# Row fetches of a graph kernel: SP takes one chunk of every eighth unit and ScalarE none

## The chip, the cores and the metric

One core of a Trainium2 chip. The metric is the time of one execution on the device in microseconds (us); lower is better. The engines are TensorE (PE; its weight loads are shown as PEld), VectorE (DVE), ScalarE (ACT), GpSimd (POOL) and SyncE (SP). SP, ACT and POOL can start transfers (DMAs) on queues of their own; "SPq" and "ACTq" in the rows are the queues of SP and ACT.

## The reference

A graph of 12,500 nodes with 128 float32 features each and 200,000 edges (source, destination, type 0 to 3, weight), sorted by destination. Two blocks follow one another; the first holds two layers, each of which sums over the edges:

```
h = relu(layernorm(x))
# _rgcn_conv, twice: (W1, root1, b1), relu, then (W2, root2, b2)
ew = (edge_weight - min) / (max - min + 1e-8)
m = sum over r of (edge_type == r) * (h[src] @ W[r]) * ew
out = segment_sum(m, dst) + h @ root + bias
x = x + out
h = relu(layernorm(x))
x = x + segment_sum(edge_weight * h[src], dst) @ W.T + b
```

So there are three sums over all edges, and each needs, for every edge, one row of 128 numbers (512 bytes) of a table that is picked by the edge's source node.

## The kernel before, in words

**Rounds, units, chunks.** The three sums are rounds 0, 1 and 2 (`r` in the code). Round 0 reads the normalised nodes (`table0`), round 1 a table with one row per node and type (`table1`, written by round 0), round 2 the normalised nodes after the first block (`table2`, written by round 1). The edges of a round are cut into 1,563 chunks of 128 edges (`C`), 4 chunks to a group and 16 chunks (`UC`) to a unit: 98 units (`NU`), the last with 11 chunks. Everything is unrolled over the units. A round's table must be stored whole before the next round reads it.

**Gathers.** POOL brings the rows of a chunk with one indirect DMA, which takes 128 row numbers from `idx` and puts one row into each of 128 partitions of a slot of `rows` (L557 to 560). The buffers hold four units (`RING`). POOL's order is written out in `gather_unit` (L562): for each unit it waits for the unit's row numbers (`s_idx`, made by VectorE once TensorE is done with the unit four before), and at the second chunk of each group for TensorE to have begun the group two before (`paced`, L289; `LEAD`). The first four units of round 0 are gathered from the input `x` itself.

**Chunks fetched otherwise.** Chunk 12 (`SK`) of some units is not gathered by POOL but fetched row by row, with 128 plain copies of 512 bytes each (`is_single`, L237):

- SP takes every fourth unit (`by_sp`, L233: the units 3, 7, 11, ..., without unit 3 of round 0) into the two buffers of `spare`. `single_rows` (L481) loads eight addresses (`OB`) from a list in on-chip memory into registers and issues eight copies, and so on; `singles` (L505) spreads a chunk over four units, 32 rows in each, and the last part is issued in the unit two before the one that uses it. SP does this between its other work, in program order: storing the tables (L425, L440), loading `h_rows` and `x_rows`, and storing the result (L466).
- ACT takes every eighth unit of rounds 1 and 2 (`by_act`, L241: the units 9, 17, ..., 89) into `spare_a`. `act_rows` (L777) issues 16 rows per unit, after the unit's activations.

The addresses are byte offsets, worked out once by VectorE during the setup (L1193 to 1203) from lists that SP loads (L407 to 413).

**Use.** TensorE takes each chunk as it lands. It waits for the chunk's semaphore (`wait_rows`, L262), then multiplies the 128 rows with a window matrix that VectorE has made (0 or the edge's weight), which sums them by destination: L975 in round 0 (192 columns), L1016 in rounds 1 and 2 (48 columns). `chunk_rows` (L281) says which buffer a chunk lies in. VectorE adds the sums to the accumulator (L1223), and per unit one tile of 128 nodes is finished by TensorE, ACT and VectorE and stored by SP. Before the units begin, VectorE and TensorE turn the edge lists and test whether the fast path may be used (`narrow`); only that path is taken here.

```python
def by_sp(r, u):
    return u % SE == SE - 1 and (r > 0 or u >= SE)
def by_act(r, u):
    return r > 0 and u % AE == 1 and AE < u < AO * AE
def is_single(r, u, k=SK):
    return k == SK and (by_sp(r, u) or by_act(r, u))
...
# gather_unit, POOL
    if paced(r, u, k):
        eng.wait_ge(s_begun, u * UG + k // CG + (r * NG + 1 - LEAD))
    if not is_single(r, u, k):
        gather(table, v * UC + k, rows_signal(u, k))
```

Of the kernel before, what the change touches and what calls it, by code (L numbers as in the profile page):

```python
# [4 lines left out]
P = 128  # L5
# [8 lines left out]
EARLY = 6  # L14
OB = 8
SE = 4
AE = 8
LEAD = 2
# [5 lines left out]
def build(nc, x, src, dst, etype, weight, W1, root1, b1, W2, root2, b2, W3, b3, out):  # L24
# [16 lines left out]
    NO = NU // SE  # L41
    AO = NU // AE
    last_units = NU - (NI - 1) * RING
# [25 lines left out]
    with ctx:  # L69
        def sb(name, shape, dt=fp32):  # L70
            return ctx.enter_context(nc.sbuf_tensor(name, shape, dt))

        def sem(name):
            return ctx.enter_context(nc.semaphore(name))
# [15 lines left out]
        single_src, single_type = sb("single_src", [NO, P], i32), sb("single_type", [NO, P], i32)  # L90
        spare_a = sb("spare_a", [P, 2, D])
        act_src, act_type = sb("act_src", [AO, P], i32), sb("act_type", [AO, P], i32)
        act_at = [sb(f"act_at{r}", [AO, P], i32) for r in range(2)]
        single_at = [sb(f"single_at{r}", [NO, P], i32) for r in range(3)]
# [68 lines left out]
        s_single_list = sem("s_single_list")  # L163
        s_by_act = [sem(f"s_by_act{b}") for b in range(2)]
        s_idx_part, s_agg_part = sem("s_idx_part"), sem("s_agg_part")
# [67 lines left out]
        def by_sp(r, u):  # L233

            return u % SE == SE - 1 and (r > 0 or u >= SE)

        def is_single(r, u, k=SK):  # L237

            return k == SK and (by_sp(r, u) or by_act(r, u))

        def by_act(r, u):  # L241

            return r > 0 and u % AE == 1 and AE < u < AO * AE

        def act_number(r, u):

            return (r - 1) * (AO - 1) + u // AE - 1

# [13 lines left out]
        def wait_rows(eng, r, u, k):  # L262

            if u == NU - 1:
                eng.wait_ge(s_tail[k], 16 * (r + 1))
            elif is_single(r, u, k) and by_act(r, u):
                n = act_number(r, u)
                eng.wait_ge(s_by_act[n % 2], 16 * P * (n // 2 + 1))
            elif is_single(r, u, k):
                n = single_number(r, u // SE)  # L270
                so_far = len(range(n, single_number(r, 0 if r else 1) - 1, -2))
                eng.wait_ge(s_single[r][n % 2], 16 * P * so_far)
            elif k == SK:
                eng.wait_ge(rows_signal(u, k), single_gathers(r, u))
            elif k % CG < CG - 1:
                v = u % RING
                per_round = NI if v < last_units - 1 else NI - 1
                both = 2 if k % CG == CG - 2 else 1
                eng.wait_ge(s_row[v * UG + k // CG][k % CG], 16 * both * (r * per_round + u // RING + 1))

        def chunk_rows(r, u, k):  # L281

            if is_single(r, u, k) and by_act(r, u):
                return spare_a[:, act_number(r, u) % 2, :]
            if is_single(r, u, k):
                return single_buffer(single_number(r, u // SE))
            return rows[:, u % RING * UC + k, :]
# [65 lines left out]
        def _(eng):  # L353
# [54 lines left out]
            for to, arr in ((single_src, src), (single_type, etype)):  # L408
                eng.dma_start(to[:, :], arr[0:last].rearrange("(j c e) -> j c e", c=SE * UC, e=P)[:, (SE - 1) * UC + SK, :]
                              ).then_inc(s_single_list, 16)  # L410
            for to, arr in ((act_src, src), (act_type, etype)):
                eng.dma_start(to[:, :], arr[0:AO * AE * UC * P].rearrange("(j c e) -> j c e", c=AE * UC, e=P)[:, UC + SK, :]
                              ).then_inc(s_single_list, 16)

            for b in range(NB):
# [65 lines left out]
            def single_rows(r, j, lo, hi):  # L481

                n = single_number(r, j)
                if lo == 0:
                    if n == 0:
                        eng.wait_ge(s_single_at, 7)
                    elif n > 1:
                        r0, j0 = divmod(n - 1, NO)
                        u = j0 * SE + SE - 1
                        if r0 == 0:  # L490
                            eng.wait_ge(s_half, 2 * u + 2)
                        else:
                            eng.wait_ge(s_agg, (r0 - 1) * NU + u + 1)
# [124 lines left out]
        def _(eng):  # L618
# [157 lines left out]

            def act_rows(r, u):  # L777

                j, part = divmod(u + AE - 1, AE)
                if not 0 < j < AO:  # L780
                    return
                n = act_number(r, j * AE + 1)
                if part == 0:
                    if j == 1:
                        eng.wait_ge(s_single_at, 7)
                        for s in range(2):
                            eng.wait_ge(s_stored[s], stored_by(r, s, 0))
                    if n > 1:
                        r0, j0 = divmod(n - 2, AO - 1)
                        eng.wait_ge(s_agg, r0 * NU + (j0 + 1) * AE + 2)  # L790
                table = in_bytes[r]
                for p in range(part * P // AE, (part + 1) * P // AE, OB):
                    found = nc.values_load_multi_w_load_instructions(
                        act_at[r - 1][j:j + 1, p:p + OB], engines=(mybir.EngineType.Activation,), min_val=0,
                        max_val=table.shape[1] - row_bytes,
                        skip_runtime_bounds_check_because="the lists name nodes of the graph alone")[1]
                    for k in range(OB):
                        eng.dma_start(spare_a[p + k:p + k + 1, n % 2, :].bitcast(mybir.dt.uint8),
                                      table[0:1, bass.ds(found[k], row_bytes)]).then_inc(s_by_act[n % 2], 16)

            def fast(r):

                def unit(i, v):
# [3 lines left out]
                    if not first(u, 1):  # L807
                        eng.wait_ge(s_acc, u * UG + (r * NG + UG) if not isinstance(u, int) else r * NG + min(u * UG + UG, NG))
                        prep(r, u - 1, (v - 1) % 2)
                    act_rows(r, u)  # L810
                units(unit)
# [258 lines left out]
        def _(eng):  # L1070
# [117 lines left out]
            def clear_rest():  # L1188
# [3 lines left out]

            eng.wait_ge(s_single_list, 64)  # L1193
            eng.tensor_scalar(single_at[0][:, :], single_src[:, :], float(row_bytes), None, ALU.mult).then_inc(s_single_at, 1)
            eng.tensor_scalar(single_at[2][:, :], single_src[:, :], float(2 * row_bytes), None, ALU.mult).then_inc(s_single_at, 1)
            eng.tensor_scalar(single_at[1][:, :], single_type[:, :], float(row_bytes), None, ALU.mult).then_inc(s_single_at, 1)
            eng.tensor_scalar(act_at[1][:, :], act_src[:, :], float(2 * row_bytes), None, ALU.mult).then_inc(s_single_at, 1)
            eng.tensor_scalar(act_at[0][:, :], act_type[:, :], float(row_bytes), None, ALU.mult).then_inc(s_single_at, 1)
            eng.wait_ge(s_single_at, 5)
            eng.scalar_tensor_tensor(out=act_at[0][:, :], in0=act_src[:, :], scalar=float(R * row_bytes),  # L1200
                                     in1=act_at[0][:, :], op0=ALU.mult, op1=ALU.add).then_inc(s_single_at, 1)
            eng.scalar_tensor_tensor(out=single_at[1][:, :], in0=single_src[:, :], scalar=float(R * row_bytes),
# [314 lines left out]
```

## Time and profile before

| | us |
|---|---|
| median of 3 runs (lowest, highest) | 5777.22 (5776.45, 5778.41) |
| span of the profiled execution | 5774.9 |
| busy: POOL | 4343.6 |
| busy: TensorE, matmuls | 3158.5 |
| busy: VectorE | 1415.7 |
| busy: ACT | 439.1 |

The profile shows one execution. Its span runs from the first to the last instruction; the time of a run is measured around it and is here 2.3 us longer in the median (5777.22 against 5774.9). Busy time counts an engine's own instructions; issuing DMAs is not counted for SP and ACT; for POOL, the indirect gathers are counted with the time that the profile gives them. "Idle before" is the time in which an engine stood before an instruction, and what ended it. "Issue" stands for a pause in which the engine waited for nothing that the profile shows. PEclk is the granted clock of TensorE as a share of full speed. In a row of the windows, "15.10 (x16)" is 15.10 us busy in 16 instructions; an instruction that reaches into a window is counted there.

### The profile page before, as it was taken

Reading aid. Unit: us, or ns where it says so; the run is one execution under the profiler, and the core shown is the slowest. Engines: PE = TensorE matmul, PEld = TensorE weight load, DVE = VectorE, ACT = ScalarE, POOL = GpSimd, SP = SyncE. Lnnn points to the kernel's source line nnn. Section 1 sums busy time; section 2 is a strip of 40 time slices with the busy share of each in tenths; the row PEclk is TensorE's granted clock in tenths of the full one; section 3 lists DMA queues with packets and bytes.
Section 4 is the critical chain, followed back from the end, with each engine's and each line's share of the span. In section 5 each row is a group of like instructions: output and inputs, shape, how many; then the busy total and the mean of one; then the engine's idle time right before and its main releaser. Section 6 shows DMA issues by size and latency. Waiting matters only on the chain.

```text
span 5774.9 us, 61089 instructions
## 1 busy us (share of the span) xinstructions
PE 3158.5 (55%) x11399; PEld 2521.8 (44%) x11399; DVE 1415.7 (25%) x5042; ACT 439.1 (8%) x1183; POOL 4343.6 (75%) x4604
## 2 busy tenths in 40 slices
PE   3766666666666545444444444444444445444454
PEld 2655544544555434333334443434444444444443
DVE  7433333333333222122212222211111111111111
ACT  5111111111111000000000000000000000000000
POOL 7777777777777677777777777777777777777777
PEclk7878788788877655555555555555555555555555
DMA  6222222222222222222222222222222222222222
GB/s 173 82 76 74 73 75 74 73 75 74 73 75 74 61 62 62 61 60 62 62 60 61 62 62 60 62 59 60 62 62 60 62 62 60 62 62 61 60 62 58
DMA packets 285830, 392.59 MB, mean 68 GB/s; under 512 B 92011, under 2 KB 199360, under 8 KB 285440
## 3 DMA queue, kind: packets, MB, share of 16 engines
q0 software_dynamic: 147072, 301.50, 20.0%
q1 hardware_dynamic: 132736, 85.70, 4.9%
q14 instruction: 299, 2.45, 0.1%
q8 instruction: 91, 1.49, 0.1%
q10 hardware_dynamic: 5632, 1.45, 0.1%
HBM read 336.95 MB, written 51.34 MB: 67 GB/s over the span
## 4 chain that ended last, share of the span: by engine, by line
POOL 74%; issue 24%; PE 1%; DMA 1%; DVE 0%; ACT 0%; POOLq 0%; DVEq 0%
POOL rows L558 74%; DMA rows<-table,idx 1%; PE bank L975 0%; PE bank L915 0%; PE bank L893 0%; PE bank L908 0%; PE bank L923 0%; DMA table<-st 0%; DMA table<-sums 0%; DMA st<-in_src_dram 0%; PE bank L924 0%; DVE win L1342 0%; PE bank L1016 0%; DVE acc L1223 0%; POOLq L69 0%
## 5 line engine op out<-in xcount | busy, mean ns | idle before, releaser
L558 POOL DMA_INDIRECT rows<-table,idx x4532 | 4276.9, 944 | 1402.1 <-issue 1378.0
L1016 PE MATMUL bank<-win,rows 128*128 128x48 f32 x6112 | 1816.9, 424 | 1938.7 <-DMA rows<-table,idx 1917.4
L1016 PEld LDWEIGHTS bank<-win,rows 128*128 128x128 f32 x6112 | 1474.6, 317 | 2281.5 <-DMA rows<-table,idx 2261.1
L975 PE MATMUL bank<-win,rows 128*128 128x192 f32 x3080 | 850.0, 404 | 634.9 <-DMA rows<-table,idx 490.2
L975 PEld LDWEIGHTS bank<-win,rows 128*128 128x128 f32 x3080 | 587.4, 226 | 846.9 <-DMA rows<-table,idx 670.2
L1223 DVE TENSOR_TENSOR acc<-acc,bank 128x48 f32 x1173 | 237.8, 203 | 1106.0 <-PE bank L893 956.6
L1342 DVE TENSOR_SCALAR win<-iota,key,sw_col 128x192 f32<-128x192 f32 x1563 | 501.5, 391 | 18.2 <-PE bank L908 16.2
L688 ACT ACTIVATE tile_T<-acc 128x128 f32<-128x128 f32 x196 | 60.4, 309 | 2852.5 <-DVE acc L1223 2852.5
L1285 DVE TENSOR_SCALAR idx<-src_col 128x16 int32<-128x16 int32 x98 | 18.5, 191 | 829.7 <-PE bank L1016 829.7
L893 PE MATMUL bank<-sums,W1s 128*128 128x192 f32 (+1 forms) x784 | 218.7, 445 | 0.4 <-ACT sums L736 0.4
L1372 DVE TENSOR_TENSOR bank<-bank,rel 128x384 f32<-128x384 f32 x392 | 218.6, 558 | 0.7 <-issue 0.2
L1292 DVE SCALAR_TENSOR_TENSOR idx<-src_col,type_col 128x16 int32<-128x16 int32 x98 | 18.5, 191 | 772.1 <-PE bank L1016 772.1
L893 PEld LDWEIGHTS bank<-sums,W1s 128*128 128x128 f32 x784 | 205.1, 280 | 0.9 <-ACT sums L736 0.9
L1273 DVE TENSOR_TENSOR st<-bank,x_rows 128x128 f32<-128x128 f32 x98 | 28.6, 292 | 709.3 <-PE bank L947 709.3
L1094 DVE BATCH_NORM_STATS2 stats<-bank 128x6 f32<-128x128 f32 x98 | 29.2, 299 | 677.9 <-PE bank L945 677.9
L915 PE MATMUL bank<-W2s,tile_T 128*128 128x512 f32 x194 | 147.9, 858 | 0.0
L1376 DVE TENSOR_TENSOR win<-bank,w_col 128x384 f32<-128x384 f32 x196 | 109.0, 556 | 6.8
L1376 DVE TENSOR_TENSOR win<-bank,sw_col 128x384 f32<-128x384 f32 x196 | 109.0, 556 | 6.8
L623 ACT ACTIVATE std<-mv,eps 128x1 f32<-128x1 f32 (+3 forms) x127 | 37.2, 293 | 822.3 <-DVE mv L1100 822.3
L701 ACT ACTIVATE acc<-bank,b2s 128x128 f32<-128x128 f32 x98 | 36.0, 367 | 740.8 <-PE bank L924 740.8
L736 ACT ACTIVATE sums<-bank 128x384 f32<-128x384 f32 x196 | 85.6, 495 | 5.6 <-PE bank L975 5.6
L678 ACT ACTIVATE hT<-bank 128x128 f32<-128x128 f32 x98 | 27.2, 277 | 756.6 <-PE bank L901 756.6
(123 smaller groups left out, 1235.4 us busy)
## 6 DMA issues: line engine op xcount, KB each, us to landing
spare<-table SPq DMA_DIRECT2D x9088, 0.5 KB
rows<-table,idx POOLq DMA_INDIRECT x4532, 2.5
spare_a<-table ACTq DMA_DIRECT2D x2816, 0.5 KB
table<-st SPq DMA_DIRECT2D x146, 256.0 KB, 2.4
x_rows<-table SPq DMA_DIRECT2D x49, 128.0 KB
x_rows<-in_x_dram SPq DMA_DIRECT2D x48, 128.0 KB
h_rows<-table SPq DMA_DIRECT2D x48, 128.0 KB, 2.3
out_dram<-st SPq DMA_DIRECT2D x48, 128.0 KB, 2.1
```

Of the source, the lines that this page charges most:

```text
L558: eng.indirect_dma_start(out=rows[:, slot, :], out_offset=None, in_=table[:, :], in_offset=bass.IndirectOffsetOnAxis(ap=idx[:, slot:slot + ...
L623: eng.activation(std[:, p, 0:n], mv[:, p, 0:n, 1], ACT.Sqrt, bias=eps[:, 0:1]).then_inc(s_std, 1)
L688: eng.activation(tile_T[:, s, :], columns(t), ACT.Copy).then_inc(s_prep, 1)
L736: eng.activation(sums[:, v % 2, 2 * h:2 * h + w, :].rearrange("p g w -> p (g w)"), half_ps[v % 2 * 2 + h][:, 0:w * RW], ACT.Copy).then_inc ...
L893: ins = eng.matmul(mix_ps[:, 0:w], W1s[:, k, :], rhs(k), start=(k == 0), stop=(k == R - 1))
L915: eng.matmul(wide_of(t)[:, :], inner_of(t, s), W2s[:, :, :].rearrange("p r d -> p (r d)"), start=True, stop=True).then_inc(s_fin, 1)
L975: ins = eng.matmul(half_ps[v % 2 * 2 + h][:, q % 2 * RW:(q % 2 + 1) * RW], chunk_rows(0, u, q * CG + k), wide[:, v % 2, q * CG + k, :], st ...
L1016: ins = eng.matmul(agg_of(u, v, q)[:, q * W:(q + 1) * W], chunk_rows(r, u, q * CG + k), window[:, slot, :], start=(k == 0), stop=(k == n - 1))
L1223: eng.tensor_tensor(a, a, sums_ps, ALU.add).then_inc(s_acc, 1)
L1342: ins = eng.tensor_scalar(wide[:, v % 2, q * CG + k, :], iota[:, 0:RW], key0[:, bass.ds(c, 1)], sw_col[:, bass.ds(c, 1)], ALU.is_equal, AL ...
L1372: eng.tensor_tensor(match_ps[:, 0:n, :], iota_ps.unsqueeze(1).to_broadcast([P, n, W]), rel[:, bass.ds(c + lo, n)].unsqueeze(2).to_broadcas ...
L1376: eng.tensor_tensor(slots, match_ps[:, 0:n, :], wt[:, bass.ds(c + lo, n)].unsqueeze(2).to_broadcast([P, n, W]), ALU.mult).then_inc(s_windo ...
```

## The change

SP now takes every eighth unit (7, 15, 23, ..., without unit 7 of round 0) and loads sixteen addresses at a time. A chunk is thus spread over eight units, 16 rows in each. ACT fetches no rows any more; its buffers, lists, semaphores and address operations are gone. The chunks that neither fetches are gathered by POOL, in the place in its order that they have in the unit.

```diff
...
 XR = 4
 BT = 7
 EARLY = 6
-OB = 8
-SE = 4
-AE = 8
+OB = 16
+SE = 8
 LEAD = 2
 SETTLED = 12
 LN_EPS = 1e-5
...
     NU = -(-NG // UG)
     NI = -(-NU // RING)
     NO = NU // SE
-    AO = NU // AE
     last_units = NU - (NI - 1) * RING
     last_chunks = C - (NU - 1) * UC
     CT = -(-C // P)
...
         rows = sb("rows", [P, NSLOT, D])
         spare = sb("spare", [P, 2, D])
         single_src, single_type = sb("single_src", [NO, P], i32), sb("single_type", [NO, P], i32)
-        spare_a = sb("spare_a", [P, 2, D])
-        act_src, act_type = sb("act_src", [AO, P], i32), sb("act_type", [AO, P], i32)
-        act_at = [sb(f"act_at{r}", [AO, P], i32) for r in range(2)]
         single_at = [sb(f"single_at{r}", [NO, P], i32) for r in range(3)]
...
         s_single = [[sem(f"s_single{r}{b}") for b in range(2)] for r in range(3)]
         s_single_at = sem("s_single_at")
         s_single_list = sem("s_single_list")
-        s_by_act = [sem(f"s_by_act{b}") for b in range(2)]
         s_idx_part, s_agg_part = sem("s_idx_part"), sem("s_agg_part")
         s_stats, s_mv, s_std, s_rstd, s_shift, s_norm, s_tab = (
...
         def is_single(r, u, k=SK):
-            return k == SK and (by_sp(r, u) or by_act(r, u))
-
-        def by_act(r, u):
-
-            return r > 0 and u % AE == 1 and AE < u < AO * AE
-
-        def act_number(r, u):
-
-            return (r - 1) * (AO - 1) + u // AE - 1
+            return k == SK and by_sp(r, u)
         def single_number(r, j):
...
             if u == NU - 1:
                 eng.wait_ge(s_tail[k], 16 * (r + 1))
-            elif is_single(r, u, k) and by_act(r, u):
-                n = act_number(r, u)
-                eng.wait_ge(s_by_act[n % 2], 16 * P * (n // 2 + 1))
             elif is_single(r, u, k):
                 n = single_number(r, u // SE)
                 so_far = len(range(n, single_number(r, 0 if r else 1) - 1, -2))
...
         def chunk_rows(r, u, k):
-            if is_single(r, u, k) and by_act(r, u):
-                return spare_a[:, act_number(r, u) % 2, :]
             if is_single(r, u, k):
                 return single_buffer(single_number(r, u // SE))
             return rows[:, u % RING * UC + k, :]
...
             for to, arr in ((single_src, src), (single_type, etype)):
                 eng.dma_start(to[:, :], arr[0:last].rearrange("(j c e) -> j c e", c=SE * UC, e=P)[:, (SE - 1) * UC + SK, :]
                               ).then_inc(s_single_list, 16)
-            for to, arr in ((act_src, src), (act_type, etype)):
-                eng.dma_start(to[:, :], arr[0:AO * AE * UC * P].rearrange("(j c e) -> j c e", c=AE * UC, e=P)[:, UC + SK, :]
-                              ).then_inc(s_single_list, 16)
-
             for b in range(NB):
                 eng.wait_ge(s_tab, b + 1)
                 for lo, hi, n in block_parts(b):
...
                 n = single_number(r, j)
                 if lo == 0:
                     if n == 0:
-                        eng.wait_ge(s_single_at, 7)
+                        eng.wait_ge(s_single_at, 4)
                     elif n > 1:
                         r0, j0 = divmod(n - 1, NO)
                         u = j0 * SE + SE - 1
...
                 for t in range(NT - 3, NT):
                     own_out(t)
-            def act_rows(r, u):
-
-                j, part = divmod(u + AE - 1, AE)
-                if not 0 < j < AO:
-                    return
-                n = act_number(r, j * AE + 1)
-                if part == 0:
-                    if j == 1:
-                        eng.wait_ge(s_single_at, 7)
-                        for s in range(2):
-                            eng.wait_ge(s_stored[s], stored_by(r, s, 0))
-                    if n > 1:
-                        r0, j0 = divmod(n - 2, AO - 1)
-                        eng.wait_ge(s_agg, r0 * NU + (j0 + 1) * AE + 2)
-                table = in_bytes[r]
-                for p in range(part * P // AE, (part + 1) * P // AE, OB):
-                    found = nc.values_load_multi_w_load_instructions(
-                        act_at[r - 1][j:j + 1, p:p + OB], engines=(mybir.EngineType.Activation,), min_val=0,
-                        max_val=table.shape[1] - row_bytes,
-                        skip_runtime_bounds_check_because="the lists name nodes of the graph alone")[1]
-                    for k in range(OB):
-                        eng.dma_start(spare_a[p + k:p + k + 1, n % 2, :].bitcast(mybir.dt.uint8),
-                                      table[0:1, bass.ds(found[k], row_bytes)]).then_inc(s_by_act[n % 2], 16)
-
             def fast(r):
                 def unit(i, v):
...
                     if not first(u, 1):
                         eng.wait_ge(s_acc, u * UG + (r * NG + UG) if not isinstance(u, int) else r * NG + min(u * UG + UG, NG))
                         prep(r, u - 1, (v - 1) % 2)
-                    act_rows(r, u)
                 units(unit)
                 prep(r, NT - 1, (NT - 1) % 2)
                 if r == 1:
...
                 eng.wait_ge(s_tabled[1], TABLED[1])
                 eng.memset(acc[:, ZB * BT * P:ACC], 0.0).then_inc(s_zero, 1)
-            eng.wait_ge(s_single_list, 64)
+            eng.wait_ge(s_single_list, 32)
             eng.tensor_scalar(single_at[0][:, :], single_src[:, :], float(row_bytes), None, ALU.mult).then_inc(s_single_at, 1)
             eng.tensor_scalar(single_at[2][:, :], single_src[:, :], float(2 * row_bytes), None, ALU.mult).then_inc(s_single_at, 1)
             eng.tensor_scalar(single_at[1][:, :], single_type[:, :], float(row_bytes), None, ALU.mult).then_inc(s_single_at, 1)
-            eng.tensor_scalar(act_at[1][:, :], act_src[:, :], float(2 * row_bytes), None, ALU.mult).then_inc(s_single_at, 1)
-            eng.tensor_scalar(act_at[0][:, :], act_type[:, :], float(row_bytes), None, ALU.mult).then_inc(s_single_at, 1)
-            eng.wait_ge(s_single_at, 5)
-            eng.scalar_tensor_tensor(out=act_at[0][:, :], in0=act_src[:, :], scalar=float(R * row_bytes),
-                                     in1=act_at[0][:, :], op0=ALU.mult, op1=ALU.add).then_inc(s_single_at, 1)
+            eng.wait_ge(s_single_at, 3)
             eng.scalar_tensor_tensor(out=single_at[1][:, :], in0=single_src[:, :], scalar=float(R * row_bytes),
                                      in1=single_at[1][:, :], op0=ALU.mult, op1=ALU.add).then_inc(s_single_at, 1)
             eng.wait_ge(s_flag, 1)
```

## Rows read from the trace of the kernel before

**Rows 1.** The page: busy time, the chain by engine, the costliest group.

```profile
PE 3158.5 (55%) x11399; PEld 2521.8 (44%) x11399; DVE 1415.7 (25%) x5042; ACT 439.1 (8%) x1183; POOL 4343.6 (75%) x4604
...
POOL 74%; issue 24%; PE 1%; DMA 1%; DVE 0%; ACT 0%; POOLq 0%; DVEq 0%
...
L558 POOL DMA_INDIRECT rows<-table,idx x4532 | 4276.9, 944 | 1402.1 <-issue 1378.0
```

**Rows 2.** What POOL waited for: us in total, times, longest us.

```profile
POOL rows L558 <- issue: 1397.2, 4581, 0.3
POOL rows L558 <- DMA table<-sums: 12.0, 1, 12.0
POOL rows L558 <- DMA table<-st: 8.5, 1, 8.5
```

**Rows 3.** Timeline of POOL: start, length (us), operation, [idle before <-releaser].

```profile
88.12 0.94 POOL L558 DMA_INDIRECT rows<-table,idx  x1 [0.30 <-issue]
...
1930.67 0.94 POOL L558 DMA_INDIRECT rows<-table,idx  x1 [0.30 <-issue]
1943.57 0.94 POOL L558 DMA_INDIRECT rows<-table,idx  x1 [11.96 <-DMA table<-sums]
...
3850.01 0.94 POOL L558 DMA_INDIRECT rows<-table,idx  x1 [0.30 <-issue]
3859.43 0.94 POOL L558 DMA_INDIRECT rows<-table,idx  x1 [8.47 <-DMA table<-st]
...
5765.93 0.94 POOL L558 DMA_INDIRECT rows<-table,idx  x1 [0.30 <-issue]
```

**Rows 4.** What TensorE waited for, columns as in rows 2.

```profile
PE bank L1016 <- DMA rows<-table,idx: 1917.4, 1773, 7.9
```

**Rows 5.** Windows of rounds 0 and 1; the first line names the columns.

```profile
core 0: us, PE busy (x) PEld busy (x) DVE busy (x) ACT busy (x) POOL busy (x), PEclk, DMA share, GB/s
0.00:1943.57 1943.57, 1270.87 (x4853) 977.42 (x4853) 710.15 (x2609) 305.07 (x791) 1460.29 (x1548) 0.81 0.30 82
1943.57:3859.43 1915.86, 942.55 (x3225) 760.26 (x3224) 394.83 (x1464) 103.86 (x294) 1441.56 (x1529) 0.50 0.23 61
```

**Rows 6.** Windows: units 10, 11, 96 of round 0; 8, 9, 96 of round 1.

```profile
206.90:226.87 19.97, 13.79 (x54) 10.63 (x52) 7.51 (x28) 2.29 (x6) 15.07 (x16) 0.83 0.33 93
226.87:245.60 18.73, 11.59 (x44) 8.88 (x45) 4.91 (x19) 2.29 (x6) 14.16 (x15) 0.82 0.29 83
1898.21:1918.19 19.98, 14.62 (x54) 11.96 (x53) 7.22 (x26) 2.29 (x6) 15.10 (x17) 0.75 0.27 72
2100.90:2120.87 19.97, 9.89 (x33) 7.82 (x33) 4.01 (x15) 1.06 (x3) 15.10 (x16) 0.50 0.21 55
2120.87:2139.59 18.72, 9.25 (x33) 7.72 (x33) 4.06 (x15) 1.06 (x3) 14.14 (x15) 0.50 0.25 68
...
3817.56:3837.53 19.97, 9.71 (x33) 7.82 (x33) 1.95 (x10) 1.06 (x3) 15.09 (x16) 0.50 0.20 53
```

**Rows 7.** The DMA view: queues (packets, MB, share), issues (count, KB).

```profile
q0 software_dynamic: 147072, 301.50, 20.0%
q1 hardware_dynamic: 132736, 85.70, 4.9%
...
spare<-table SPq DMA_DIRECT2D x9088, 0.5 KB
...
spare_a<-table ACTq DMA_DIRECT2D x2816, 0.5 KB
```

**Rows 8.** Timeline of SP's queue: one part of 32 copies in round 0.

```profile
224.45 0.38 SPq L428 DMA_DIRECT2D table<-st  x1
...
225.94 13.23 SPq L502 DMA_DIRECT2D spare<-table  x32
```

**Rows 9.** What SP's queue and what ACT waited for, columns as in rows 2.

```profile
SPq L471 <- DVE st L1273: 514.8, 46, 39.0
...
ACT tile_T L688 <- DVE acc L1223: 2852.5, 194, 47.0
```

## The prediction

> **What bounds the kernel now.** I read the page first. GpSimd (POOL) is busy for 75% of the span, more than any other engine, and the chain of work that ended last is 74% POOL line 558 and 24% "issue"; line 558 is the indirect gather [rows 1]. Its idle time is nearly all "issue", the pause that an engine makes between two instructions when it waits for nothing. The list of POOL's waits says so per instruction: 4,581 pauses of at most 0.3 us hold 1,397 us [rows 2]. Of the 1,402.1 us of idle time before the gathers from the table only 1,402.1 - 1,378.0 = 24.1 us are real waits [rows 1], and 20.5 of these are the two changes of round [rows 2].
>
> So the time should be the number of gathers times one interval. From the timeline: round 0 has 1,476 gathers from the table, the first at 88.12 and the last at 1930.67, so the interval is 1842.55 / 1,475 = 1.2492 us. Rounds 1 and 2 have 1,528 each: (3850.01 - 1943.57) / 1,527 = 1.2485 and (5765.93 - 3859.43) / 1,527 = 1.2485 [rows 3]. The three counts make the 4,532 of the page.
>
> Everything else waits for the gathers. TensorE's longest wait is for the gathered rows, 1,917 us in rounds 1 and 2 [rows 4]. In round 1 it is busy for 943 of 1,916 us at a granted clock of 0.50, the lower of its two levels (1.2 of 2.4 GHz), and still waits; in round 0 it is busy for 1,271 of 1,944 us at a mean of 0.81 [rows 5].
>
> **What one gather is worth where the change acts.** A unit has 16 chunks of 128 edges. Where SP or ScalarE (ACT) fetches chunk 12, POOL issues 15 gathers. Single units in the windows show it directly: in round 1, unit 8 (16 gathers) lasts 19.97 us and unit 9 (ACT's) 18.72; in round 0, unit 10 (16 gathers) lasts 19.97 and unit 11 (SP's) 18.73 [rows 6]. A chunk taken off POOL saves 1.24 or 1.25 us, whoever takes it.
>
> **The change, part by part.**
>
> *Gathers that return to POOL.* Before, SP takes units 7, 11, ... 95 of round 0 (23) and 3, 7, ... 95 of rounds 1 and 2 (24 each), 71 chunks; ACT takes units 9, 17, ... 89 of rounds 1 and 2, 22 chunks. Together 93; the issue list shows the same, 9,088 = 71 x 128 row copies by SP and 2,816 = 22 x 128 by ACT [rows 7]. After, SP takes units 15, ... 95 of round 0 (11) and 7, ... 95 of rounds 1 and 2 (12 each), 35 chunks. So 93 - 35 = 58 gathers return: 12 in round 0, 12 + 11 = 23 in each of the others. Cost: 12 x 1.2492 + 46 x 1.2485 = 15.0 + 57.4 = **72.4 us**, all on the path. By the two differences of units, 58 x 1.24 = 71.9 and 58 x 1.25 = 72.5.
>
> *SP's load.* One of SP's parts in round 0 is 32 copies in 13.23 us, 0.41 us each, its three further loads of eight addresses included, and 1.1 us lie between the end of the store's issue (224.83) and the part's first copy [rows 8]. After, a part is 16 copies behind one load: some 1.1 + 16 x 0.41 = 8 us in a unit of 20 us. I cost it at nothing; the cover is POOL's gathers of the same unit. The new load of sixteen is in no row; its ends are below nothing (fewer loads) and as much again as the 1.1 us, and both vanish in the 12 us that are left. The last part is issued in the unit two before the one that uses it, as before, so its margin grows. SP's other work (table stores, loads of x and h) only stands behind shorter parts; SP already waits 515 us for VectorE in its longest group alone [rows 9].
>
> *ACT's load.* 2,816 copies and their address loads go, with ACT's wait for its buffer and, at the first part of a round, for the stored table. Sixteen copies at SP's 0.41 us are some 6.6 us, behind which ACT's next activation could stand, but ACT waits 2,853 us for VectorE in one group [rows 9]. Worth nothing.
>
> *Setup.* Two of SP's list loads (L411 to 413) and three small VectorE operations (L1197 to 1201) go, and the lists for SP get half as many rows. The first blocks of the table can then be stored a little sooner, but POOL did not wait for the table: the gather at 88.12 follows the raw ones after the usual 0.30 us [rows 3]. Nothing.
>
> *DMA.* 7,424 row copies (58 x 128) leave the hardware queues and 58 gathers join the software queue. The 16 engines are busy for 0.30 of round 0 and 0.23 of round 1 [rows 5], so there is room. Whether the copies slow POOL is the one open price. Unit 96 of rounds 0 and 1 has no row fetch beside it (the last ones belong to units 89 and 95) and 16 gathers in 19.98 and 19.97 us [rows 6]: no slower and no faster than units full of fetches. Bounds for the interval are therefore +-0.0007 us, the gap between round 0 and the others, which over 4,590 gathers is +-3.2 us; I take zero.
>
> *Changes of round.* 11.96 and 8.47 us [rows 3] hang on the last two units, whose chunks neither kernel fetches apart (units 96 and 97). I keep them, with +-2 us for how queues happen to stand.
>
> **Sum.** The profiled execution spans 5774.9 us; with 72.4 it would be 5847.3. The median of the runs, 5777.22, is 2.3 us above that span, which I carry over: **5849.6 us**, 1.25% slower. The difference from before that a measurement of this kernel can tell is about 0.2%, 12 us.
>
> **Rivals.**
>
> *Not slower: the row copies were holding POOL back.* Place: the 1.249 us interval of line 558. If small copies on the other queues lengthened it, taking 7,424 of them away would shorten it. The point from which it decides: 72.4 us over 4,590 gathers, 0.0158 us or 1.26% of the interval. Taking out all copies would have to show more than that, and unit 96 shows 1.2481 to 1.2488 against 1.2485 [rows 3, 6]; for it speaks only that round 0, with 82 GB/s against 61, has an interval longer by 0.0007 us [rows 3, 5]. At half that point the time is 5813, at the full one 5777. Chance 1.5 in 100.
>
> *No change: the transfers, not their issue, are the limit.* Whoever starts them, the same 128 rows of 512 bytes per chunk go over the same 16 engines, so moving 58 chunks would cost nothing: 5777. The queues speak against it: the two largest fill 20.0 + 4.9 = 25% of the engines' span [rows 7], and POOL's interval does not follow the moved bytes, 55 or 68 GB/s in units 8 and 9 at 1.248 us a gather in both [rows 6]. The Trainium skill, DMA: Bandwidth & Descriptors, section "Issuing engines are not separate DMA queues", says that DMAs of all issuers interleave on the same 16 engines, and that several issuers only save the sequencer's issue time, usually small beside the DMA. By that rule alone the sum would be zero; this trace agrees with the first half and not with the "usually small", since here one issue repeats every 1.249 us on the engine that bounds. Chance 1 in 100.
>
> *Slower by much more: SP is late.* If the load of sixteen made SP's part outlast its unit, TensorE would stand at chunk 12, the pacing wait would stop POOL two groups later, and each of 35 chunks would add the delay: 10 us each would give 5849.6 + 350 = some 6200 us. A part would have to take over 20 us, against 8 reckoned and 13.2 for twice the copies [rows 8]. Chance 1 in 100.
>
> *TensorE in round 0.* If its granted clock fell to 0.50 throughout, 1,271 x 0.81 / 0.50 = 2,059 us of work would exceed the round's 1,944 + 15 = 1,959 and add up to 100 us: some 5950. But units now last longer per matmul, and units of 16 gathers at 0.75 and at 0.83 took the same 19.98 and 19.97 us [rows 6]. Chance 1.5 in 100.
>
> **How the numbers follow.** The forecast has the remaining 95 in 100. Its range adds the bounds above: -0.5 and +0.1 for the price of a gather, +-3.2 for the interval, +-2 for the changes of round, and +-2 for runs of another execution (the three shown spread over 2.0); all at one end would be -7.7 and +7.3, so **5842 to 5857**. The rivals hold 5 in 100, so the range need not reach them. Faster by over 0.2%: 0.01; within 0.2%: 0.015 (the two rivals that give the gathers back, mostly at 5777); slower: 0.975.
>
> **What would show it.** After: line 558 with 4,590 gathers from the table at 944 ns; POOL's real waits still near 24 us; every unit without SP's chunk 20.0 us, SP's 18.7; rounds 1 and 2 longer by 28.7 us each, round 0 by 15.0; SP's parts x16 in about 7 us, and none of ACT's copies. I am wrong if the interval leaves 1.248 to 1.250 us, if TensorE shows a wait for the spare rows, or if the pacing wait (POOL for TensorE's matmul) grows past a few us.

## The result and the profile after

| | before | after |
|---|---|---|
| median of 4 runs (lowest, highest), us | 5777.56 (5776.45, 5778.41) | 5849.71 (5848.83, 5859.67) |
| ratio, with its 95% interval | | 1.0129 [1.0115, 1.0144] |

The changed kernel is 72.2 us slower in the median (5849.71 - 5777.56), 1.25%; the ratio in the table is not taken from the two medians, which give 1.0125, inside its interval.

The page of the kernel after: busy times, the chain by engine, and the group of the gathers, which is now line 535. These lines answer to [rows 1].

```profile
PE 3186.8 (54%) x11399; PEld 2542.8 (43%) x11399; DVE 1418.3 (24%) x5039; ACT 439.6 (8%) x1183; POOL 4408.4 (75%) x4662
...
POOL 73%; issue 24%; PE 1%; DVE 1%; DMA 1%; ACT 1%; SPq 0%; POOLq 0%; ACTq 0%; DVEq 0%
...
L535 POOL DMA_INDIRECT rows<-table,idx x4590 | 4342.6, 946 | 1420.0 <-issue 1395.7
```

There are 4,590 gathers from the table in place of 4,532, and POOL is still the engine of the chain. Idle time that is not "issue" is 1420.0 - 1395.7 = 24.3 us, against 24.1: no wait was added. What POOL waited for says the same line by line (us in total, times, longest us), as [rows 2] did:

```profile
POOL rows L535 <- issue: 1414.6, 4638, 0.3
POOL rows L535 <- DMA table<-sums: 12.1, 1, 12.1
POOL rows L535 <- DMA table<-st: 8.5, 1, 8.5
POOL rows L535 <- PE bank L927: 3.4, 11, 0.3
```

The last line has its like in the list of the kernel before:

```profile
POOL rows L558 <- PE bank L975: 3.7, 12, 0.3
```

These pauses, put down to TensorE, last 0.3 us each, as long as the "issue" pauses: they are no added wait either.

One thing in this page differs from before: a gather has a mean of 946 ns, not 944. The page shows the slowest of the four executions (5859.67 us; the other three took 5848.83 to 5849.90). A second profile of the same kernel (the last experiment, 5847.95 us) has 944 ns, and the readings by round below are taken from it. First the windows of its three rounds; columns: us, busy us and instructions of PE, PEld, DVE, ACT, POOL, granted clock, DMA share, GB/s.

```profile
0.00:1957.98 1957.98, 1280.28 (x4853) 990.92 (x4853) 712.30 (x2606) 305.23 (x791) 1471.03 (x1560) 0.80 0.30 81
1957.98:3902.32 1944.34, 951.91 (x3225) 763.53 (x3224) 394.42 (x1464) 103.86 (x294) 1463.39 (x1552) 0.50 0.22 60
3902.32:5846.20 1943.88, 950.70 (x3322) 787.16 (x3322) 310.49 (x971) 30.18 (x98) 1463.35 (x1551) 0.50 0.23 60
```

Against [rows 5], round 0 is longer by 1957.98 - 1943.57 = 14.4 us and round 1 by 1944.34 - 1915.86 = 28.5. Round 2 takes the rest, 71.3 - 14.4 - 28.5 = 28.4 of the spans' difference (5846.2 - 5774.9). TensorE's clock hardly moves, and its busy time grows by 9 us in each of these two rounds, in which it still waits for rows. The timeline of POOL at the ends of the rounds in this second profile (start us, length us, operation, [idle before <-releaser]) answers to [rows 3]:

```profile
87.14 0.95 POOL L535 DMA_INDIRECT rows<-table,idx  x1 [0.30 <-issue]
...
1945.33 0.94 POOL L535 DMA_INDIRECT rows<-table,idx  x1 [0.30 <-issue]
1957.98 0.94 POOL L535 DMA_INDIRECT rows<-table,idx  x1 [11.70 <-DMA table<-sums]
...
3892.90 0.94 POOL L535 DMA_INDIRECT rows<-table,idx  x1 [0.30 <-issue]
3902.32 0.94 POOL L535 DMA_INDIRECT rows<-table,idx  x1 [8.47 <-DMA table<-st]
...
5837.29 0.95 POOL L535 DMA_INDIRECT rows<-table,idx  x1 [0.30 <-issue]
```

Round 1 now has 1,551 gathers: (3892.90 - 1957.98) / 1,550 = 1.2483 us, before 1.2485. The two changes of round are 11.70 and 8.47 us, before 11.96 and 8.47. Round 0 has 1,488 gathers from the table, (1945.33 - 87.14) / 1,487 = 1.2496 us apart, before 1.2492. What grew is the number of gathers; their interval differs by at most 0.0004 us, the changes of round by 0.3 us. The windows of single units of round 1 show it at the place of the change (units 8, 9 and 7 of the second profile, in this order), beside [rows 6]:

```profile
2116.55:2136.52 19.97, 9.49 (x33) 7.76 (x33) 4.01 (x15) 1.06 (x3) 15.09 (x16) 0.50 0.21 55
2136.52:2156.50 19.98, 9.86 (x33) 7.84 (x33) 4.08 (x15) 1.06 (x3) 15.11 (x16) 0.50 0.24 66
...
2097.83:2116.55 18.72, 9.08 (x33) 7.67 (x33) 4.13 (x15) 1.06 (x3) 14.15 (x16) 0.50 0.24 67
```

Unit 9, which ScalarE had shortened to 18.72 us, lasts 19.98 like its neighbour; unit 7, which SP still serves, lasts 18.72.

SP's queue after, two parts of round 0 in the first profile (start us, length us, line, operation):

```profile
414.43 0.43 SPq L369 DMA_DIRECT2D x_rows<-in_x_dram  x1
...
416.58 5.55 SPq L479 DMA_DIRECT2D spare<-table  x16
...
433.34 0.38 SPq L405 DMA_DIRECT2D table<-st  x1
...
435.45 5.11 SPq L479 DMA_DIRECT2D spare<-table  x16
```

A part is 16 copies in 5.6 or 5.1 us, and its first copy starts 1.7 us after the issue before it ended (414.86 to 416.58, 433.72 to 435.45). The rest of the unit is left for the issue of stores and loads and for waiting.

Not every part is that short. The first chunk of rounds 1 and 2 is not spread over all the units before it: `singles` fetches it in two parts of 64 rows, in units 0 and 1, before and after. SP's queue at the start of round 1, first in the kernel before, then after (first profile):

```profile
1944.15 82.85 SPq L502 DMA_DIRECT2D spare<-table  x192
...
1962.93 51.20 SPq L479 DMA_DIRECT2D spare<-table  x128
```

Before, SP copies for 83 us on end, as long as four units; its first 64 copies alone outlast their unit of 20 us (27 us in the trace). TensorE still shows no wait for the spare rows in either kernel: unit 3 uses the first 128 rows, whose last copy starts at 1999 us, at 2020.7 us.

### The profile page after: what moved, and what is told of

Same layout as the page of the kernel before. It is cut to its first block, busy times and chain, and to the rows that moved or that the text cites. A ratio compares the mean times of both kernels' runs of the same rounds, so it can differ in the third digit from the quotient of the medians.

```text
span 5857.9 us, 45081 instructions
## 1 busy us (share of the span) xinstructions
PE 3186.8 (54%) x11399; PEld 2542.8 (43%) x11399; DVE 1418.3 (24%) x5039; ACT 439.6 (8%) x1183; POOL 4408.4 (75%) x4662
## 4 chain that ended last, share of the span: by engine, by line
POOL 73%; issue 24%; PE 1%; DVE 1%; DMA 1%; ACT 1%; SPq 0%; POOLq 0%; ACTq 0%; DVEq 0%
POOL rows L535 73%; DMA rows<-table,idx 0%; PE bank L927 0%; ACT acc L605 0%; PE bank L867 0%; PE bank L845 0%; DVE stats L1046 0%; DVE win L1290 0%; SPq L340 0%; SPq L351 0%; PE bank L824 0%; DMA win<-in_dst_dram 0%; ACT rows L605 0%; ACT acc L646 0%; DVE mv L1052 0%
## 5 line engine op out<-in xcount | busy, mean ns | idle before, releaser
L535 POOL DMA_INDIRECT rows<-table,idx x4590 | 4342.6, 946 | 1420.0 <-issue 1395.7
L968 PE MATMUL bank<-win,rows 128*128 128x48 f32 x6204 | 1844.0, 423 | 1989.3 <-DMA rows<-table,idx 1969.3
L968 PEld LDWEIGHTS bank<-win,rows 128*128 128x128 f32 x6204 | 1496.1, 317 | 2342.1 <-DMA rows<-table,idx 2323.7
L927 PEld LDWEIGHTS bank<-win,rows 128*128 128x128 f32 x3104 | 602.4, 229 | 847.7 <-DMA rows<-table,idx 668.2
L875 PEld LDWEIGHTS bank<-tile_T,root2s 128*128 128x128 f32 x194 | 51.7, 267 | 77.5 <-issue 77.5
```

What stands on the lines that cost most here:

```text
L535: eng.indirect_dma_start(out=rows[:, slot, :], out_offset=None, in_=table[:, :], in_offset=bass.IndirectOffsetOnAxis(ap=idx[:, slot:slot + ...
L875: eng.matmul(own_ps, root2s[:, :], inner_of(t, s), start=True, stop=False)
L927: ins = eng.matmul(half_ps[v % 2 * 2 + h][:, q % 2 * RW:(q % 2 + 1) * RW], chunk_rows(0, u, q * CG + k), wide[:, v % 2, q * CG + k, :], st ...
L968: ins = eng.matmul(agg_of(u, v, q)[:, q * W:(q + 1) * W], chunk_rows(r, u, q * CG + k), window[:, slot, :], start=(k == 0), stop=(k == n - 1))
```

## The experiments

In each, "before" is the kernel before, run again on the same chip: 5776.5 us in the first four and 5776.72 in the last four. Times are medians of four runs, of two in the seventh; the figure behind a time is its ratio to before, with a 95% interval. Experiments 1, 2, 4 and 8 start from the changed kernel, 3, 5, 6 and 7 from the kernel before.

### 1. No row copies at all

```diff
         def by_sp(r, u):
-            return u % SE == SE - 1 and (r > 0 or u >= SE)
+            return False
...
-                singles(0, u)
...
-                singles(1, u)
...
-                singles(2, u)
```

> Neither SP nor ScalarE fetches a row; GpSimd gathers all 4,689 chunks. Theory (each gather returned to GpSimd costs its interval of 1.2485 to 1.2492 us, and the row copies cost it nothing): 93 more gathers than before, 23 of them in round 0, 23 x 1.2492 + 70 x 1.2485 = 116.1 us, so 5777.6 + 116 = 5893.7 us, with an interval of 1.2485 as in the kernel before. Rival (copies on the other queues lengthen the interval, x ns per copy): 11,904 copies less than before give back 11.9 us per ns of x, so 5882 at 1 ns and 5870 at 2 ns, with an interval shorter by 2.6 ns per ns of x.

Measured: 5891.51 us, 1.0198 [1.0181, 1.0215], 115.0 us over before. The theory said 116.1, and 1 ns per copy would have made it 104. The group of the gathers, with its idle time:

```profile
L532 POOL DMA_INDIRECT rows<-table,idx x4625 | 4365.0, 944 | 1431.0 <-issue 1405.3 <-DMA table<-sums 11.9 <-DMA table<-st 8.4
...
L532 POOL DMA_INDIRECT rows<-in_x_dram,idx x64 | 63.8, 996 | 20.4 <-issue 19.2 <-DVE idx L1037 1.2
```

The mean is 944 ns, as with 11,904 copies beside it. The interval did not shrink by the rival's 2.6 ns per ns of x either. POOL's first and last gather of round 1:

```profile
1973.23 0.94 POOL L532 DMA_INDIRECT rows<-table,idx  x1 [11.87 <-DMA table<-sums]
...
3922.98 0.94 POOL L532 DMA_INDIRECT rows<-table,idx  x1 [0.30 <-issue]
```

(3922.98 - 1973.23) / 1,562 = 1.2482 us with no copies, 1.2483 in the second profile of the changed kernel (4,480 copies), 1.2485 before. The 1.1 us by which the sum came out too high are 0.1 ns per copy, and less than the 3.0 us over which these four runs spread. So the copies issued elsewhere cost GpSimd nothing that these runs can tell, and taking them away gives nothing back.

### 2. Every copy issued twice

```diff
+        spare_x = sb("spare_x", [P, 2, D])
...
-                eng.wait_ge(s_single[r][n % 2], 16 * P * so_far)
+                eng.wait_ge(s_single[r][n % 2], 32 * P * so_far)
...
+                also = spare_x[:, n % 2, :].bitcast(mybir.dt.uint8)
...
-                        eng.dma_start(to[p + k:p + k + 1, :], table[0:1, bass.ds(found[k], row_bytes)]
-                                      ).then_inc(s_single[r][n % 2], 16)
+                        for here in (to, also):
+                            eng.dma_start(here[p + k:p + k + 1, :], table[0:1, bass.ds(found[k], row_bytes)]
+                                          ).then_inc(s_single[r][n % 2], 16)
```

> The changed kernel, but SP issues every copy twice, the second into a buffer that nothing reads: 8,960 copies, nearly the 9,088 of SP before, beside the 4,590 gathers of after. Theory: the copies are hidden, a part is 32 copies in some 13 us of a 20 us unit, and the time stays at 5849.7 (within 2 us). Rival (x ns of GpSimd per copy): 4,480 x, 5854 at 1 ns and 5859 at 2 ns. SP late: over 5,900, with TensorE waiting for the spare rows.

Measured: 5848.13 us, 1.0125 [1.0108, 1.0142], 71.6 over before. The rows of the DMA view (queue: packets, MB, share of 16 engines; then the issues) show that the copies were there:

```profile
q1 hardware_dynamic: 132408, 85.61, 4.8%
...
spare<-table SPq DMA_DIRECT2D x4480, 0.5 KB
spare_x<-table SPq DMA_DIRECT2D x4480, 0.5 KB
```

and the group of the gathers that it is as it was:

```profile
L538 POOL DMA_INDIRECT rows<-table,idx x4590 | 4332.0, 944 | 1419.4 <-issue 1393.5
```

The fourth experiment, on the same chip, without the second copies (and with loads of eight), took 5848.07. So 4,480 more copies changed the median by 0.1 us, where the runs of this experiment spread over 2.6: by that spread a copy that has a price for GpSimd has one under 0.6 ns. With the first experiment this settles the price that the prediction had left open, from both sides.

### 3. Only ScalarE's part: no copies by ScalarE

```diff
         def by_act(r, u):
-            return r > 0 and u % AE == 1 and AE < u < AO * AE
+            return False
...
-                    act_rows(r, u)
```

> The kernel before, but ScalarE fetches no rows (its 22 chunks go to GpSimd); SP stays as before, with loads of eight. Theory: 22 x 1.2485 = 27.5 us, so 5805.0. Rival (the change's cost came mostly from SP's part, the loads of sixteen or the longer spread, and ScalarE's copies were worth little or were in the way of its own work): under 5800.

Measured: 5804.29 us, 1.0049 [1.0032, 1.0066], 27.8 us over before; the theory said 27.5. ScalarE's 22 chunks are worth what GpSimd's gathers of them cost.

### 4. Loads of eight addresses

```diff
-OB = 16
+OB = 8
 SE = 8
```

> The changed kernel with loads of eight addresses in place of sixteen. Theory: the loads are hidden, 5849.7 within 2 us. Rival (the load of sixteen is part of the 72 us, for better or worse): more than 5 us away.

Measured: 5848.07 us, 1.0124 [1.0107, 1.0141]. That is 71.6 us over before; the changed kernel with loads of sixteen (experiment 8) is 71.1 over its before. Whether a load takes eight addresses or sixteen has no part in the 72 us that these runs can tell. The loads themselves are in the trace, as the register loads of the line that fetches the addresses (count: min/median/max ns, first and last start). Sixteen at a time, in the kernel after:

```profile
L474 SPq TENSOR_LOAD <-single_at x280: 1135/1264/1699, 172.2 to 5738.2; - x140
```

and eight at a time, in this experiment:

```profile
L474 SPq TENSOR_LOAD <-single_at x560: 686/791/1263, 171.9 to 5730.6; - x187
```

280 x 1.264 = 354 us of SP's time against 560 x 0.791 = 443: a saving on an engine that waits anyway.

### 5. Only SP's part

```diff
-OB = 8
-SE = 4
+OB = 16
+SE = 8
 AE = 8
```

> The kernel before with only SP's part of the change: every eighth unit and loads of sixteen; ScalarE goes on fetching its 22 chunks. Theory: 36 gathers more than before, 12 in each round, 12 x 1.2492 + 24 x 1.2485 = 45.0 us, so 5821.5 on this chip (5776.5 + 45.0); with the 27.8 us that the kernel without ScalarE's copies cost over before it makes the whole change, 72.8. Rival (the parts hide or hold each other): the two parts do not add up to some 72 us, by 5 us or more.

Measured: 5820.69 us, 1.0076 [1.0059, 1.0092], 44.0 us over before; the theory said 45.0. With the 27.8 us of the third experiment the two parts make 71.8 us, and the whole change on the same chip 71.1 (the eighth experiment). The parts add up. (`OB` holds for both engines, so ScalarE's loads take sixteen addresses in this run too.)

### 6. The other way: ScalarE takes every fourth unit

```diff
-AE = 8
+AE = 4
...
-                j, part = divmod(u + AE - 1, AE)
+                j, part = divmod(u + AE, AE)
```

> The other way: the kernel before, but ScalarE takes every fourth unit of rounds 1 and 2 (5, 9, ... 93: 46 chunks, not 22), 32 copies per unit, begun one unit earlier. Theory: 24 gathers less than before, 24 x 1.2485 = 30.0 us, so 5746.5, faster than both kernels. Rival (32 copies of some 13 us hold up ScalarE's own activations, so that TensorE waits for them and the pacing wait holds GpSimd): 5776 or more, with GpSimd waiting for TensorE.

Measured: 5746.24 us, 0.9947 [0.993, 0.9963], 30.5 us under before and 101.6 under the changed kernel of the same group of runs: faster than both. The timeline of ScalarE and its queue in round 1 shows what the copies do to its own work (start us, length us; ACTq are the copies):

```profile
2320.79 13.56 ACTq L798 DMA_DIRECT2D spare_a<-table  x32
...
2334.40 0.29 ACT L623 ACTIVATE std<-mv,eps 128x1 f32<-128x1 f32 x1 [14.12 <-issue]
...
2335.19 0.46 ACT L628 ACTIVATE st<-bank,shift,rstd 128x128 f32<-128x128 f32 x1 [0.49 <-DVE shift L1108]
...
2338.76 0.31 ACT L688 ACTIVATE tile_T<-acc 128x128 f32<-128x128 f32 x1 [3.12 <-DVE acc L1223]
```

The 32 copies take 13.6 us, and the square root of the unit's variance (L623) stands behind them, with 14.12 us idle before it. There is still room: before the last of these activations (L688) ScalarE waits 3.12 us for VectorE again. GpSimd's waits (us in total, times, longest us) show no more than 6.4 us for TensorE, all in round 0 (L975), in 21 pauses of the usual 0.3 us:

```profile
POOL rows L558 <- issue: 1386.8, 4547, 0.3
...
POOL rows L558 <- PE bank L975: 6.4, 21, 0.3
```

### 7. Where the cover ends: SP loads its addresses one by one

```diff
-OB = 8
+OB = 1
 SE = 4
```

(on top of the edit of experiment 3)

> Where the cover of SP's copies ends: no copies by ScalarE, SP as before (every fourth unit, 32 copies per unit), but each copy behind a load of its own address. The reference point is 5804 (loads of eight). From the parts in the traces a copy without a load takes 0.32 us and a load of eight some 1.0; with 0.5 to 1.0 per single load a part lasts 26 to 42 us and outlasts its unit of 20. Theory: the cover is gone, all units last as long as SP's parts, at least 7,000 us, and TensorE waits for the spare rows. Rival (single loads overlap the copies, or lateness does not reach GpSimd): 5804 to 5850.

Measured: 8524.45 us, 1.4756 [1.4727, 1.4786]. The page's chain, by engine and by line:

```profile
SPq 86%; issue 12%; POOL 1%; DVE 1%; ACT 0%; PE 0%; DMA 0%; POOLq 0%; ACTq 0%; DVEq 0%
SPq L497 54%; SPq L502 31%; POOL rows L558 1%; SPq L428 0%; SPq L388 0%; SPq L451 0%; ACT acc L628 0%; SPq L445 0%; SPq L471 0%; PE bank L974 0%; ACT rows L628 0%; DVE stats L1093 0%; SPq L370 0%; DVE win L1341 0%; DMA rows<-table,idx 0%
```

The chain has left POOL: 86% of it is SP, 54% the address loads (L497) and 31% the copies (L502). The timeline of SP's queue shows the rate, and lines of the list of waits (us in total, times, longest us) how the lateness reaches the gathers:

```profile
3000.34 44.91 SPq L502 DMA_DIRECT2D spare<-table  x51
```

```profile
DVE st L1272 <- DMA x_rows<-table: 2028.6, 46, 50.0
...
PE bank L1015 <- DMA spare<-table: 1906.6, 48, 45.6
...
POOL rows L558 <- PE bank L1015: 1808.8, 71, 39.2
...
ACT st L712 <- DMA table<-st: 1054.1, 67, 19.1
...
PE bank L974 <- DMA spare<-table: 454.5, 23, 20.2
```

The loads by themselves (count: min/median/max ns):

```profile
L497 SPq TENSOR_LOAD <-single_at x9088: 423/499/1103, 98.8 to 8485.2; - x198
```

51 copies in 44.91 us are 0.88 us each, so a part of 32 lasts 28 us and outlasts its unit of 20. TensorE waits for the spare rows once for each chunk of SP: 48 times in rounds 1 and 2 (L1015), 1906.6 / 48 = 39.7 us each, and 23 times in round 0 (L974), 19.8 us each. POOL then waits for TensorE. SP's other work is late as well, since it stands behind the copies: ScalarE waits 1,054 us for the storing of table rows (L712), VectorE 2,029 us for `x_rows` (L1272). This is the rival "SP is late", at the place that the prediction gave. It is a matter of SP's part against the unit, unit after unit: 14 us for 32 copies behind loads of eight is free, 28 is not. Where between them the limit lies, no run tells.

### 8. The changed kernel again

> The changed kernel once more, for another profile: that of before it shows 1.2508 us per gather and a span of 5857.9, its other executions 5848 to 5850. Theory (that one execution was slower throughout, for no reason in the kernel): 1.2485 here, 5849 us. Rival (the changed kernel's gathers are slower by 0.002 us under the profiler): 1.2508 again.

Measured: 5847.85 us, 1.0124 [1.0107, 1.0141]. The group of the gathers in this profile:

```profile
L535 POOL DMA_INDIRECT rows<-table,idx x4590 | 4332.1, 944 | 1419.3 <-issue 1393.5 <-DMA table<-sums 11.7 <-DMA table<-st 8.5
...
L535 POOL DMA_INDIRECT rows<-in_x_dram,idx x64 | 63.5, 993 | 20.4 <-issue 19.2 <-DVE idx L1040 1.2
```

944 ns, and 1.2483 and 1.2484 us from start to start in rounds 1 and 2. The 946 ns of the first profile belong to that execution and not to the kernel.

All kernels but that of experiment 7 in one table, by the gathers that they have more or less than before:

| kernel | gathers | us against before | us per gather |
|---|---|---|---|
| 6, ScalarE every fourth unit | -24 | -30.5 | 1.27 |
| 3, no ScalarE | +22 | +27.8 | 1.26 |
| 5, SP halved | +36 | +44.0 | 1.22 |
| after (first runs) | +58 | +72.2 | 1.24 |
| 4, loads of eight | +58 | +71.6 | 1.23 |
| 2, copies twice | +58 | +71.6 | 1.23 |
| 8, after again | +58 | +71.1 | 1.23 |
| 1, no copies | +93 | +115.0 | 1.24 |

## Why the prediction was right

**The bound.** Right: POOL's gathers set the end before and after, and the time is their number times the interval. The table above is a straight line over gathers from -24 to +93: no kernel lies more than 1.3 us off its gathers times 1.2485, though SP's part, ScalarE's and the loads were changed one by one and together.

**The gathers that return.** 58 x about 1.2485 = 72.4 us was the sum; 72.2 was measured, and 71.1 to 71.6 in three later groups of four runs (4, 2 and 8). That the forecast of 5849.6 lies within 0.2 us of the median is luck, then: the later groups lie some 1 us under the sum. By round it was 15.0, 28.7 and 28.7 forecast, and 14.4, 28.5 and 28.4 in the second profile. The small rest has its rows. In rounds 1 and 2 the interval is 1.2483 us and not 1.2485. In round 0 it is longer, 1.2496 against 1.2492, which adds 0.6 us; but the first gather from the table starts 1.0 us sooner (87.14 against 88.12), and the first change of round is 0.3 us shorter. The sooner start is no gain of the shorter setup, which the prediction put at nothing: in experiments 3, 5 and 6, with the old setup, it is at 86.8 to 87.3 us too.

**A reading that was a little off.** The prediction called 24.1 us of POOL's idle time real waits. 3.7 us of POOL's waits are the 12 pauses of the usual 0.3 us that the list puts down to TensorE; what is left are the two changes of round, 20.5 us.

**What was costed at nothing.** SP's load: a part takes 1.7 + 5.6 = 7.3 us (8 reckoned), and neither loads of eight nor twice the copies move the time that these runs can tell. Two errors of the reckoning partly cancel here: the time to the first copy was put at 1.1 us and is 1.7, the 16 copies at 6.6 us and are 5.6, since no load stands between them any more. The load of sixteen, which no row of before showed, costs 1.26 us and lies inside the bounds given (up to 2.2 us to the first copy). Two things the prediction left out: the parts of 64 rows at the start of rounds 1 and 2, and that a part may outlast its unit as these do, so that "over 20 us" for a part is not yet late; late is a chunk that is not complete when its unit comes. ScalarE's load: shown from both sides, by 22 chunks fewer and 24 more. The copies' effect on POOL's interval, the one open price, was set to zero between +-3.2 us; removing all copies left the time 1.1 us under the sum, and doubling SP's moved it by 0.1.

**The rivals.** "The row copies were holding POOL back" and "the transfers are the limit" fall with the result itself, since both put the time at or near 5777; experiments 1 and 2 show why: with copies from none to 11,904 the gathers keep their 944 ns, and the time follows the gathers alone. A third rival was not named, that the gathers hold each other up, each waiting for the transfers of those before it. Then one that starts after a pause should be shorter. It is not: behind pauses of 8 to 12 us a gather takes 0.94 us [rows 3], and in the trace of experiment 7 the 138 gathers that start over 5 us after the one before take 0.943 us in the mean. The Trainium skill, DMA: Bandwidth & Descriptors, section "Issuing engines are not separate DMA queues", says that starting DMAs from several engines saves only the sequencer's time for starting them, usually small beside the DMA itself. From that the prediction read a sum of zero, though its words leave room for the issue time. Here moving a chunk's issue from GpSimd to another engine is worth the whole 1.25 us, because GpSimd's issue is the bound and the 16 engines are filled to 25% [rows 7]. "SP is late" did not occur in the change, and experiment 7 shows what it looks like when it does. The 10 us per chunk that the prediction took for its sum were an example, worked out from no row; in experiment 7 the time is 2,720 us over the 5804 of experiment 3, 38 us for each of SP's 71 chunks. "TensorE in round 0" did not occur: its granted clock was 0.80 in round 0 of the second profile, 0.81 before.

**Where a stated sign misled.** The prediction named an interval outside 1.248 to 1.250 us as a sign that it is wrong. The first profile has 1.2508 us by the ends of its round 1, (3900.61 - 1961.89) / 1,550:

```profile
1961.89 0.95 POOL L535 DMA_INDIRECT rows<-table,idx  x1 [12.07 <-DMA table<-sums]
...
3900.61 0.94 POOL L535 DMA_INDIRECT rows<-table,idx  x1 [0.30 <-issue]
```

The second has 1.2483, with the same kernel. The sign was too narrow for a single execution; the median was not touched.

## What to carry to other kernels

Where one engine issues at a fixed interval without waiting, a change is worth the number of its instructions that it adds or takes away, times that interval; count them by the loops' conditions and check the count against the issue list. Work on another engine's queue was free here at 14 us in each unit of 20 and made the kernel 47% slower at 28. A single long part does no harm as long as its rows are there when their unit comes; what counts is the queue's work over the units up to that one, so compare the two before the work is moved. Here the room was there, and using more of it (ScalarE every fourth unit) beats both kernels.

## What the runs showed of the hardware that was not expected

- A load of addresses from on-chip memory into SP's registers takes 0.50 us for one address, 0.79 for eight and 1.26 for sixteen (medians in the traces of experiments 7 and 4 and of the kernel after). A further address costs 0.04 us from one to eight and 0.06 us from eight to sixteen, a load of its own 0.50.
- The mean time of a gather is not the same in every execution: 944 ns in the profiles of the kernel before and of experiments 1, 2, 3, 4 and 8, 945 in experiments 5, 6 and 7, and 946 in the first profile of the changed kernel, which has the same program as experiment 8. There it is so in all three rounds, and the pauses between gathers stay at 0.30 us. Why is open; no run here tells.
